# Layernorm statistics a tile ahead, rotary a job behind, weight casts spread differently, row maxima before rotary

**Trace summary.** One profiled execution on the slowest core, in us unless ns is written; L12 is line 12 of the kernel. 1 busy time (PEld: TensorE's weight loads), 2 busy tenths in 40 slices (PEclk: granted clock), 3 DMA queues, 4 the chain that ended last, 5 costly groups with the idle time before them and its releaser, 6 DMA issues.

```text
span 3173.8 us, 50509 instructions; the slowest of 8 cores (3139.6 to 3173.8 us)
## 1 busy us (share of the span) xinstructions
PE 2850.2 (90%) x18191; PEld 1503.7 (47%) x18498; DVE 1384.8 (44%) x2297; ACT 1070.3 (34%) x1535; POOL 308.8 (10%) x281
## 2 busy tenths in 40 slices
PE   2699646999999999998999989999999999999787
PEld 1454212554555555554444446465564655644333
DVE  3545424776777777763455522121121111213344
ACT  3445323666666666665111111111111111100000
POOL 0000000000000000001322101000010000001111
PEclk9899878999999999999999989999999999999898
DMA  8279999999667655631465967696786966867774
GB/s 206 92 86 115 115 115 125 132 113 111 89 94 107 92 85 93 107 54 61 166 198 187 323 221 256 229 343 215 278 268 238 316 239 252 294 259 265 283 247 164
DMA packets 77950, 573.64 MB, mean 181 GB/s; under 512 B 32640, under 2 KB 32912, under 8 KB 45584
## 3 DMA queue, kind: packets, MB, share of 16 engines
q0 software_dynamic: 32352, 422.38, 58.3%
q1 hardware_dynamic: 45360, 148.00, 13.1%
HBM read 601.94 MB, written 213.91 MB: 257 GB/s over the span
## 4 chain that ended last, share of the span: by engine, by line
PE 75%; DVE 8%; issue 6%; DMA 6%; another core or an unknown queue 3%; ACT 2%; DVEq 0%; POOL 0%; ACTq 0%; SPq 0%; POOLq 0%
PE pp L1225 18%; PE pb L1225 9%; PE pp L1139 7%; PE pp L1206 7%; PE pb L1157 7%; PE pb L1182 6%; PE pp L1066 6%; PE pp L1033 5%; PE pp L1037 4%; DVE mx L655 3%; PE pb L1139 3%; DMA xin<-x 1%; DMA r<-s_out,pos 1%; PE pp L1236 1%
## 5 line engine op out<-in xcount | busy, mean ns | idle before, releaser
L655 DVE TENSOR_REDUCE mx<-pb 128x1 f32<-128x512 f32 x1024 | 659.8, 686 | 252.9 <-PE pb L1157 206.0
L873 ACT ACTIVATE et<-pp 128x1024 bf16<-128x1024 f32 x512 | 524.4, 1024 | 293.5 <-PE pp L1037 293.1
L1139 PE MATMUL pp<-w2b,h 128*128 128x512 bf16 x1311 | 305.7, 389 | 43.7 <-DVE base L825 39.3
L1157 PE MATMUL pb<-kt,q 128*128 128x512 bf16 x977 | 312.5, 386 | 31.9 <-DVE mx L655 22.0
L1182 PE MATMUL pb<-vtm,et 128*128 128x129 bf16 x4096 | 326.2, 221 | 11.7 <-issue 6.7
L1206 PE MATMUL pp<-xnt,wsl 128*128 128x512 bf16 x1127 | 258.4, 387 | 85.0 <-DMA wsl<-wqp 83.5
L1182 PEld LDWEIGHTS pb<-vtm,et 128*128 128x128 bf16 x4096 | 277.2, 98 | 94.2 <-issue 20.0
L1225 PE MATMUL pp<-xtb,w1b 128*128 128x512 bf16 (+1 forms) x1614 | 291.6, 339 | 2.3 <-DVE xtb L814 1.4
L1033 PE MATMUL pp<-q,kt 128*128 128x512 bf16 x928 | 285.8, 381 | 7.8 <-DVE mx L655 1.1
L1225 PE MATMUL pp<-xtb,w3b 128*128 128x512 bf16 (+1 forms) x1578 | 284.4, 338 | 1.2
L1139 PEld LDWEIGHTS pp<-w2b,h 128*128 128x128 bf16 x1344 | 133.2, 100 | 207.6 <-issue 59.1
(11 more groups left out here) (197 smaller groups left out, 2453.9 us busy)
## 6 DMA issues: line engine op xcount, KB each, us to landing
s_out<-base SPq DMA_DIRECT2D x46, 1024.0 KB, 10.3
s_w<-w1p POOLq DMA_DIRECT2D x9, 4096.0 KB, 45.4
s_w<-w3p POOLq DMA_DIRECT2D x9, 4096.0 KB, 40.6
s_w<-w2p POOLq DMA_DIRECT2D x9, 4096.0 KB, 35.1
xin<-x SPq DMA_DIRECT2D x16, 1024.0 KB, 6.1
xres<-x SPq DMA_DIRECT2D x16, 1024.0 KB, 8.4
s_xmid<-xres SPq DMA_DIRECT2D x16, 1024.0 KB, 3.9
y<-base SPq DMA_DIRECT2D x16, 1024.0 KB, 8.3
```

The lines of the kernel that those rows point to most:

```text
L655: ve.tensor_reduce(R.mx[n // 16 % 2][:, n % 16:n % 16 + 1], R.pb[4 + n % 2][:, 0:512], AX.X, ALU.max).then_inc(S.v_max, 1)
L873: sc.activation(R.et[u % 2][:, st * 1024:(st + 1) * 1024], R.pp[st % 2][:, :], AF.Exp, scale=1.0 / HD).then_inc(S.a_e, 1)
L1139: mm = te.matmul(R.pb[job % RING][:, 0:512], R.h[:, hc * 512 + j * 128:hc * 512 + (j + 1) * 128], R.w2b[:, hc * D + n * 512:hc * D + (n + ...
L1157: te.matmul(R.pb[4 + n % 2][:, 0:512], R.q[:, u * 512 + qt * 128:u * 512 + (qt + 1) * 128], R.kt[:, g * T + kb * 512:g * T + (kb + 1) * 51 ...
```

**Starting point.**

| | us |
|---|---|
| median of three executions | 3277.74 (3174.49 to 3290.69) |
| the profiled execution | 3175.2 |
| its span, slowest core (core 2) | 3173.8 |
| mean granted TensorE clock, that core | 0.965 |
| PE, DVE, ACT, POOL busy | 2850.2, 1384.8, 1070.3, 308.8 |

**Task.**

```python
x = x + attn(layernorm(x)); x = x + ffn(layernorm(x))
# attn
q = (x @ wq + bq); k = (x @ wk + bk); v = (x @ wv + bv)      # 16 heads of q, 2 of k and v
q = q * cos + rotate_half(q) * sin;  q = q * hd ** (-0.5)
k = k * cos + rotate_half(k) * sin
scores = einsum('bqhd,bkhd->bhqk', q, k_exp) * hd ** (-0.5)
attn = softmax(scores, axis=-1)
return einsum('bhqk,bkhd->bqhd', attn, v_exp).reshape(b, s, d) @ wo + bo
# ffn: sigmoid gate, top 2 of 8
h = silu(routed_x @ w1[e].T) * (routed_x @ w3[e].T);  out_r = out_r + h @ w2[e].T * m
shared = silu(xt @ sw1.T) * (xt @ sw3.T) @ sw2.T
```

**Patch.** Six things move. (1) In stage one VectorE takes the statistics of tile t+1 before it copies tile t-1, ScalarE computes the inverse deviation of tile t+1 behind the evictions of its turn t, and `rope` of the k jobs runs a turn later. (2) The first q slices wait until 7 tiles are normalized, and bias, rotary tables and the small constants (`gwbf`, `utrib`, `rc`) are loaded later. (3) Four casts instead of eight stand between the q slices (behind slices 8, 10, 12, 14); 23 instead of 19 go out during attention, one for every 2.5 units instead of every 3. (4) In the last 16 q jobs the two row maxima of a job are taken one job later and before `rope`; the shift columns of unit 0 are built inside this loop. (5) In attention the three operations of `shift_cols` are spread over steps 1, 2 and 3; turning, evicting and the transposes of the output each come a step later. (6) The first two steps of attention wait for the last q evictions separately. `mt`, `sh` and `aon0` get other addresses.

```diff
--- before.py
+++ after.py
@@ -28,6 +28,7 @@
 NKQ = 2 * 4 + H * 4
 UNITS = 64
 VW = HD + 1
+QCACHE = (8, 10, 12, 14)
 
 NBIG, BIG = 8, 512
 NSMALL, SMALL = 7, 256
@@ -205,9 +206,9 @@
     R.rot = [at("rot0", CT, F32, 205), at("rot1", CT, F32, 12)]
 
     R.et = [at(f"et{i}", 16 * 512, BF16, 161 + 16 * i) for i in range(2)]
-    R.mt = [at(f"mt{i}", 512, BF16, 205 + i) for i in range(2)]
-    R.sh = [at(f"sh{i}", 512, BF16, 12 + i) for i in range(2)]
-    R.aon = [at("aon0", 512, BF16, 14), at("aon1", 512, BF16, 9)]
+    R.mt = [at("mt0", 512, BF16, 14), at("mt1", 512, BF16, 12)]
+    R.sh = [at(f"sh{i}", 512, BF16, 205 + i) for i in range(2)]
+    R.aon = [at("aon0", 512, BF16, 13), at("aon1", 512, BF16, 9)]
     R.raw = [at(f"raw{i}", 4 * VW, F32, 4 + 2.5 * i) for i in range(2)]
     R.mx = [at(f"mx{i}", 16, F32, 15.625 + i / 16) for i in range(2)]
     R.nm = at("nm", 4, F32, 15.75)
@@ -322,11 +323,11 @@
     for t in range(NT):
         ge(sp, S.a_xn, t - 2)
         sp.dma_start(R.xin[t % 3][:], R.x[t * 128:(t + 1) * 128, :]).then_inc(S.x_ld[t % 3], 16)
-        if t == 0:
+        if t == 2:
             sp.dma_start(R.bq2s[:], R.bq2).then_inc(S.cn_ld, 16)
             sp.dma_start(R.bk2s[:], R.bk2).then_inc(S.cn_ld, 16)
             sp.dma_start(R.bvb[:], R.bv.partition_broadcast(128)).then_inc(S.cn_ld, 16)
-        if t == 2:
+        if t == 3:
             sp.dma_start(R.cos[:], R.ropet[:, 0:T]).then_inc(S.rp_ld, 16)
             sp.dma_start(R.sin[:], R.ropet[:, T:2 * T]).then_inc(S.rp_ld, 16)
     sp.wait_ge(S.a_ao, UNITS)
@@ -404,26 +405,29 @@
         gp.dma_start(R.wsl[g][:], R.wkp[g]).then_inc(S.wk_ld, 16)
     gp.dma_start(R.wv[:], R.wvp).then_inc(S.wv_ld, 16)
     for h in range(H):
-        if 4 <= h < 8:
+        if h == 0:
+            gp.wait_ge(S.a_xn, 7)
+        elif 4 <= h < 8:
             gp.wait_ge(S.p_out, 24)
         elif h >= 8:
             gp.wait_ge(S.p_out, 24 + 4 * (h - 7))
         gp.dma_start(R.wsl[(4 + h) % NW][:], R.wqp[h]).then_inc(S.wq_ld[h % NW], 16)
-        if h >= 8:
-            dst, src = caches[h - 8]
-            gp.dma_start(dst, src).then_inc(S.cache8_ld if h < 11 else S.cache_ld, 16)
-        if h == 3:
-            gp.dma_start(R.gwbf[:].rearrange("p (c e) -> p c e", e=8),
-                         R.gwt.rearrange("(c p) e -> p c e", p=128)).then_inc(S.gw_ld, 16)
-            gp.dma_start(R.utrib[:], R.utri).then_inc(S.rc_ld, 16)
-            gp.dma_start(R.rc[:], R.rconst).then_inc(S.rc_ld, 16)
+        if h in QCACHE:
+            dst, src = caches[QCACHE.index(h)]
+            gp.dma_start(dst, src).then_inc(S.cache8_ld if QCACHE.index(h) < 3 else S.cache_ld, 16)
+    k = len(QCACHE)
     gp.wait_ge(S.p_out, 24 + 4 * H)
     gp.dma_start(R.wobf[:].rearrange("p (c o) -> p c o", o=D),
                  R.wo.rearrange("(c p) o -> p c o", p=128)).then_inc(S.wo_ld, 16)
+    gp.dma_start(R.gwbf[:].rearrange("p (c e) -> p c e", e=8),
+                 R.gwt.rearrange("(c p) e -> p c e", p=128)).then_inc(S.gw_ld, 16)
+    gp.dma_start(R.utrib[:], R.utri).then_inc(S.rc_ld, 16)
+    gp.dma_start(R.rc[:], R.rconst).then_inc(S.rc_ld, 16)
     for w in range(UNITS):
-        if w % 3 == 0 and w // 3 < 19:
-            dst, src = caches[8 + w // 3]
+        if k < len(caches) and 5 * (k - len(QCACHE)) <= 2 * w:
+            dst, src = caches[k]
             gp.dma_start(dst, src).then_inc(S.cache_ld, 16)
+            k += 1
         if w == 60:
             gp.wait_ge(S.cache8_ld, 48)
             gp.dma_start(R.w1a[:].rearrange("p (c o) -> p c o", o=384),
@@ -513,26 +517,28 @@
     ve.memset(R.onesb[:], 1.0)
     ve.memset(R.vtm[:].rearrange("p (k d) -> p k d", d=VW)[:, :, HD:VW], 1.0)
     ve.memset(R.epsb[:], 1e-5).then_inc(S.v_const, 1)
-    for t in range(NT + 5):
-        if t < NT:
-            x = R.xin[t % 3]
-            ve.wait_ge(S.x_ld[t % 3], 16 * (t // 3 + 1))
+    for t in range(-1, NT + 6):
+        if 0 <= t < NT:
+            ve.wait_ge(S.a_rs1, t + 1)
+            ge(ve, S.a_xn, t - 1)
+            ve.scalar_tensor_tensor(R.nb[t % 2][:], R.mv[t % 2][:, 0:1], -1.0, R.rstd[t % 2][:],
+                                    ALU.mult, ALU.mult).then_inc(S.v_nb, 1)
+        c, part = divmod(t - 6, 4)
+        if c >= 0 and part < 2:
+            rope(ve, own, R, S, 2 * c + part)
+        if t + 1 < NT:
+            x = R.xin[(t + 1) % 3]
+            ve.wait_ge(S.x_ld[(t + 1) % 3], 16 * ((t + 1) // 3 + 1))
             for n in range(4):
                 own.mark(ve.bn_stats(R.bst[:, n * 6:(n + 1) * 6], x[:, n * 512:(n + 1) * 512]))
             own.wait()
-            ge(ve, S.a_xn, t - 1)
-            ve.bn_aggr(R.mv[t % 2][:], R.bst[:]).then_inc(S.v_mv1, 1)
-            ve.wait_ge(S.a_rs1, t + 1)
-            ve.wait_ge(S.v_mv1, t + 1)
-            ve.scalar_tensor_tensor(R.nb[t % 2][:], R.mv[t % 2][:, 0:1], -1.0, R.rstd[t % 2][:],
-                                    ALU.mult, ALU.mult).then_inc(S.v_nb, 1)
+            ve.bn_aggr(R.mv[(t + 1) % 2][:], R.bst[:]).then_inc(S.v_mv1, 1)
+            ve.wait_ge(S.v_mv1, t + 2)
         if 1 <= t <= NT:
             ve.wait_ge(S.p_t, 2 * t)
             ve.tensor_copy(tile_cols(R.xnt, 8, t - 1, T), turned(R.pb[4 + (2 * t - 1) % 4])).then_inc(S.v_t, 1)
         c, part = divmod(t - 5, 4)
-        if c >= 0 and part < 2:
-            rope(ve, own, R, S, 2 * c + part)
-        if c >= 0 and part >= 2:
+        if 0 <= c < 4 and part >= 2:
             for j in range(2 * part - 4, 2 * part - 2):
                 tile = 4 * c + j
                 ve.wait_ge(S.p_out, 6 * c + 3 + j)
@@ -540,24 +546,30 @@
                 ve.tensor_tensor(R.vtm[:].rearrange("p (g k d) -> p g k d", g=G, d=VW)[:, :, tile, 0:HD],
                                  R.pb[(6 * c + 2 + j) % 4][:, 0:G * HD].rearrange("p (g d) -> p g d", g=G),
                                  R.bvb[:].rearrange("p (g d) -> p g d", g=G), ALU.add).then_inc(S.v_v, 1)
-    for m in range(8, NKQ):
-        rope(ve, own, R, S, m)
-        if m >= NKQ - 16:
-            for n in range(2 * (m - NKQ + 16), 2 * (m - NKQ + 16) + 2):
+    ve.wait_ge(S.v_v, 16)
+    own.mark(ve.memset(R.mt[0][:], 0.0))
+    own.wait()
+    ride = NKQ - 16
+    for m in range(8, NKQ + 1):
+        if m > ride:
+            for n in range(2 * (m - ride - 1), 2 * (m - ride)):
                 row_max(ve, R, S, n)
+        if m == ride + 8:
+            for part in range(3):
+                shift_cols(ve, own, R, S, 0, part)
+        if m < NKQ:
+            rope(ve, own, R, S, m)
     ve.wait_ge(S.v_out, NKQ)
-    for i in range(2):
-        own.mark(ve.memset(R.mt[i][:], 0.0))
+    own.mark(ve.memset(R.mt[1][:], 0.0))
     own.wait()
-    shift_cols(ve, own, R, S, 0)
 
     for u in range(UNITS + 2):
         for st in range(8):
             if u + 2 < UNITS:
                 for n in range(16 * (u + 2) + 2 * st, 16 * (u + 2) + 2 * st + 2):
                     row_max(ve, R, S, n)
-            if st == 1 and u + 1 < UNITS:
-                shift_cols(ve, own, R, S, u + 1)
+            if 1 <= st < 4 and u + 1 < UNITS:
+                shift_cols(ve, own, R, S, u + 1, st - 1)
             if u >= 2 and st == 0:
                 ve.wait_ge(S.a_raw, 4 * (u - 1))
                 ge(ve, S.q_nm, u - 3)
@@ -656,19 +668,22 @@
                      ALU.max).then_inc(S.v_max, 1)
 
 
-def shift_cols(ve, own, R, S, u):
+def shift_cols(ve, own, R, S, u, part):
 
     cols = R.mt[u % 2][:].rearrange("p (j r w) -> p j r w", j=4, r=4)
     nm = R.nm[:].unsqueeze(2).broadcast_to([128, 4, 2])
-    ve.wait_ge(S.v_max, 16 * (u + 1))
-    ge(ve, S.p_mt, u - 1)
-    own.mark(ve.tensor_reduce(R.nm[:], R.mx[u % 2][:].rearrange("p (j b) -> p j b", b=4), AX.X, ALU.max,
-                              negate=True))
-    own.wait()
-    own.mark(ve.tensor_copy(cols[:, :, 0:2, 0], nm))
-    own.wait()
-    ve.tensor_tensor(cols[:, :, 0:2, 1], nm, cols[:, :, 0:2, 0], ALU.subtract).then_inc(S.v_mt, 1)
-    ve.wait_ge(S.v_mt, u + 1)
+    if part == 0:
+        ve.wait_ge(S.v_max, 16 * (u + 1))
+        ge(ve, S.v_mt, u)
+        own.mark(ve.tensor_reduce(R.nm[:], R.mx[u % 2][:].rearrange("p (j b) -> p j b", b=4), AX.X, ALU.max,
+                                  negate=True))
+    elif part == 1:
+        own.wait()
+        ge(ve, S.p_mt, u - 1)
+        own.mark(ve.tensor_copy(cols[:, :, 0:2, 0], nm))
+    else:
+        own.wait()
+        ve.tensor_tensor(cols[:, :, 0:2, 1], nm, cols[:, :, 0:2, 0], ALU.subtract).then_inc(S.v_mt, 1)
 
 
 def rope(ve, own, R, S, m):
@@ -840,12 +855,8 @@
     sc = nc.scalar
     own = Own(sc, S.a_own)
     sc.wait_ge(S.v_const, 1)
-    for t in range(NT + 3):
-        if t < NT:
-            sc.wait_ge(S.v_mv1, t + 1)
-            own.mark(sc.activation(R.lnv[t % 2][:], R.mv[t % 2][:, 1:2], AF.Ln, bias=R.epsb[:, 0:1]))
-            own.wait()
-            sc.activation(R.rstd[t % 2][:], R.lnv[t % 2][:], AF.Exp, scale=-0.5).then_inc(S.a_rs1, 1)
+    for t in range(-1, NT + 3):
+        if 0 <= t < NT:
```

(17 more changed lines are left out.)

**Effect.** The edit saved 4.0% of the run time.

The changed kernel takes 0.9598 of the time of the kernel before (95% interval 0.9573 to 0.9623): 3040.89 to 3052.19 us, median 3046.61, where the kernel before took 3174.49 and 3175.73. That is about 128 us less. The profiled executions took 3175.2 us before and 3040.89 after.

What follows compares the result with a forecast made beforehand. TensorE was taken to bound the kernel almost everywhere except the second half of the q projection, where DMA engines are saturated. Terms summed to 159 us off 3175, about 3016; predicted 3025 us, 2965 to 3130.

Steps and rivals of the forecast that it cites:

- The bytes in the queue: q projection, end of head 0 to last slice: four casts make 20 MB, 172 us, against TensorE's 195 us; just enough.
- The q term: Second half of the q projection: TensorE waits for q slices behind casts; 125 us to be won, 115 us counted.
- the floor: q projection after 300 us, until about 535: 471 matmuls need 103 us at 0.219 each, 32 row-score matmuls 7 more.
- Stage one: First 160 us, TensorE waiting 92.1 us for normalized tiles: earlier x tiles and overlapped statistics counted as 30 us won.
- overlapped statistics: Stage one, chain of statistics, deviation and normalization: overlapping should give about 1 us a tile.
- the later loads: Stage one, x tiles sharing DMA with q slices and tables: earlier x tiles should give about 15 us.
- Attention was forecast to win 10 us: Attention, wait on row maxima: spreading the shift columns gives at most 0.3 us a unit, 10 us for 64 units.
- nothing waits for the moved casts: Attention, DMA share 0.62: the four casts moved there delay nothing; no cost was charged.
- The wait at the start of attention: Start of attention: 4 us counted as won from the wait there.
- The way to the other side: Attention: casts one per 37 us back up GpSimd, stall units 3 us, cost 190 us, end near 3205; slower 0.01.

**Why the prediction was right, and where it was mis-sized.**

The forecast was 3025 us, 2965 to 3130, and faster; measured were 3047 us. The direction and the main reason were right. The terms summed to 159 us where 128 us came, and that the total came so near is in part luck: stage one gave 15 us more than forecast, the q projection with the start of attention 23 less, and attention 19 less. The forecast also stands 9 us above its own sum, 3016 us. The range was widened upward for executions of before that took up to 3.7% longer; those are left out of the comparison.

**Main cause: the q projection had waited for weight slices queued behind expert-weight casts.** Before, TensorE waited 83.5 us in four waits for `wsl` on core 2 (74.7 to 83.5 on all cores), and between 350 and 500 us, busy about 59 of 150 us, its granted clock was 0.70 to 0.73. With four casts instead of eight between the slices no core has such a wait, TensorE has 1.00 from 150 to 340 us, and the stretch from the last normalization to the first exponential shrinks from 362.5 to 266.9 us. With the old casts put back alone it was 354.5 us with 80.5 us of waits on core 2; with the new casts put into the kernel before alone it was 274.5 us. So the casts are worth 88 us of the 95.6. The lower clock is a small part of it: on core 2 the stretch lost 98.3 us, of which the waits make 92.5 (107.6 us before, 15.1 after), and the other 6 us are left for slower matmuls.

**The bytes in the queue did tell that four casts are few enough.** The prediction set 20 MB at 116 GB/s, 172 us, against 195 us that TensorE needs up to the last head, and called that just enough. In the trace after, TensorE never waits for a slice: on core 2 the last one is issued at 246.2 us, lands 82.0 us later, and is first used at about 358 us. Some 30 us are to spare, a little less than one cast of 4 MB at 116 GB/s, 36 us. Four are shown to fit and eight not to; no run tried five to seven.

**The q term was mis-sized: 115 us forecast, 88 measured for the casts.** With the 4 us forecast for the start of attention it makes 119 us, where the whole stretch became 95.6 us shorter (98.3 on core 2). The step that failed was the floor, the time that TensorE would need behind 300 us: 471 projections and 32 row scores at 0.219 us each, 110 us, and nothing else. The last 16 jobs also wait for the row maxima on VectorE, 12.8 us before and 12.9 after. And the first exponential stood at 524 us and not at 535. Counting both, for the two terms together: 524 - 300 - 110 - 13 = 101 us. (Of the 125 us that the forecast found by its floor it counted 115 and gave no reason for the 10.)

**Stage one was mis-sized the other way: 30 us forecast, 45.5 measured.** The prediction gave overlapped statistics 1 us a tile. With the old order put back alone the last normalization came 34.1 us later, 2.1 us a tile in the mean; the later loads make the other 11.4, near the 15 forecast. The timeline of before, core 2, shows the chain that the estimate by busy time missed. In a turn with a rotary VectorE waits for the evictions, which stand behind the normalization of the same turn, and takes the next statistics only then:

```profile
101.18 2.09 ACT L851 ACTIVATE xnb<-xin,nb,rstd 128x2048 bf16<-128x2048 f32 x1 [0.48 <-DVE nb L527]
...
106.32 0.69 DVE L681 TENSOR_TENSOR qf<-qf,cos 128x512 f32<-128x512 f32 x1 [4.66 <-ACT rot L939]
...
108.33 2.47 DVE L521 BATCH_NORM_STATS2 bst<-xin 128x6 f32<-128x512 f32 x4
...
112.39 2.09 ACT L851 ACTIVATE xnb<-xin,nb,rstd 128x2048 bf16<-128x2048 f32 x1 [0.48 <-DVE nb L527]
```

That is 11.2 us from one normalization to the next. After, with the rotary a turn behind and the statistics a tile ahead, a turn with a rotary takes 6.45 us and the next, without one, 4.34:

```profile
64.10 2.09 ACT L862 ACTIVATE xnb<-xin,nb,rstd 128x2048 bf16<-128x2048 f32 x1 [0.48 <-DVE nb L524]
...
70.55 2.10 ACT L862 ACTIVATE xnb<-xin,nb,rstd 128x2048 bf16<-128x2048 f32 x1 [1.06 <-DVE nb L524]
...
74.89 2.09 ACT L862 ACTIVATE xnb<-xin,nb,rstd 128x2048 bf16<-128x2048 f32 x1 [0.86 <-DVE nb L524]
```

**Attention was forecast to win 10 us and lost 9.4.** The step that failed was "nothing waits for the moved casts", for which the forecast charged nothing. It held for semaphores only. The new steps, above all the spread shift columns, gave about what was forecast, 8.5 and 16.4 us in two comparisons: with the old casts on both sides attention took 945.7 us with the new steps and 954.2 with the old, with the new casts on both sides 963.6 and 980.0; undone alone from the kernel after, 7.6 us were lost, which by itself is within the scatter. But the DMA share of attention rose from 0.71 to 0.98, and TensorE stood 24.8 us instead of 6.3 in gaps that no semaphore ends. Waits of TensorE in attention on core 5, before and then after:

```profile
PE pb L1157 <- DVE mx L655: 5.1, 21, 0.4
PE pb L1182 <- issue: 1.8, 1, 1.8
```

```profile
PE pb L1200 <- issue: 19.2, 9, 9.2
PE pp L1055 <- issue: 6.0, 4, 2.3
...
PE pp L1051 <- issue: 3.0, 2, 2.5
PE pb L1175 <- DVE mx L667: 1.9, 4, 1.2
```

With the old casts put back alone attention was 17.9 us shorter and the gaps 12.3 us; with four casts moved behind attention it was 22.8 us shorter and the gaps 9.4; with the new casts put alone into the kernel before it was 25.8 us longer and the gaps 25.5. That the load of casts costs attention 18 to 26 us is shown, and that the gaps make about 70% of it (12.5, 15.4 and 19.2 us). Why TensorE stands is not: the gaps would fit a late supply of its instructions, whose packets the profile counts on the same 16 DMA engines. On core 5 after, 380 to 1355 us, the queues are

```profile
q0 software_dynamic: 8016, 106.71, 95.6%
q8 instruction: 68, 1.11, 0.5%
```

That is 68 packets of 16 KB for instructions beside the casts; before there were 69, with the same share of 0.5%. The Trainium skill ("Runtime: NRT & Kernel Launch", Instruction fetch mechanics) says that a sequencer fetches its next 16 KiB page by a DMA queue of its own while it runs the current one, at a cost "mostly hidden". The packet size agrees; whether this cost was hidden here, with the DMA engines full, no run shows. No run took the instruction packets apart from the casts, and the trace does not show how long a packet waited for its turn, so the cause of the gaps stays open.

**The wait at the start of attention (4 us forecast) went.** The 5.2 us on `mt`, the shift columns of unit 0, are no longer there; the kernel before with the new casts alone still had them. With some 3.5 us less wait on the last normalized tile (4.7 to 5.3 us before, 1.5 after) this fits the 7.6 us of the stretch that the casts do not explain. Putting the row maxima ahead of the rotary gave nothing: undone alone, the stretch stayed at 267.0 us.

**The way to the other side did not open.** It was that casts at the pace of the queue back up GpSimd and stall every unit by 3 us. A backlog did build up: in attention a cast took 75 to 95 us to land (medians by tensor and core), 29 to 38 before. But GpSimd was not held back: on core 2 its normalization in attention waited only for VectorE, 873.4 us in all after and 884.3 before.

**What to carry to other kernels.**

Where small loads that an engine waits for share a queue with large ones that nobody waits for, add up the bytes ahead of each small load and compare with the time until it is needed; eight casts instead of four cost 88 us here. Before moving background transfers to a stage with no DMA waits, look at its DMA share: at 0.98 these casts cost 18 to 26 us without a semaphore to show it, and four of them pushed one stage further held up that stage's own loads and made it 127 us longer. In a pipeline in program order, size an overlap from the chain between two turns in the timeline (11.2 us against 6.45) and not from the sum of busy times.

**What the runs showed of the hardware.**

With its DMA engines full, TensorE shows gaps of up to 9.2 us that no releaser ends, and their sum differs from core to core at nearly the same DMA share: in one execution 9.7 us at a share of 1.00 and 34.4 at 0.97, with attention at 945.8 and 982.1 us. Cores of one die also differed in granted clock while TensorE was busy without a pause: in one execution two of the four had 0.81 from 160 to 280 us (busy 40.00 us in each 40, with 154 matmuls), where the other two had 1.00 (busy 39.79 and 40.00, with 183 and 187). Once the waits on the row maxima set in and TensorE was busy 33.7 of 40 us, the two had 1.00 as well. They took 306 us for a stretch that took the other six 267.
